# A third PSUM bank for the transposed cross-attention scores of the first two batches

**Profiler page.** How to read it: one execution, slowest core, us unless ns; L and a number is a source line. 1 busy time by engine, 2 the same in 40 slices (tenths; PEclk the granted TensorE clock), 3 DMA queues, 4 the chain that set the end, 5 groups by cost and what they waited for, 6 DMA issues and landing times.

```text
span 519.8 us, 12990 instructions
## 1 busy us (share of the span) xinstructions
PE 480.0 (92%) x4809; PEld 334.1 (64%) x4809; DVE 395.1 (76%) x713; ACT 350.9 (68%) x1058; POOL 199.6 (38%) x264
## 2 busy tenths in 40 slices
PE   5899999999877787799999999999999999999897
PEld 3788888888644333376566675666665766655676
DVE  5799999998844946778878878888788788776352
ACT  1889898998926556666766766667677666556531
POOL 3678686632015412514424335235144243112110
PEclk9999999999999958899999999999999999999999
DMA  5716412110314656556466575475664563420200
GB/s 161 236 42 145 92 30 42 22 34 19 76 38 120 179 127 180 131 148 170 119 158 145 140 183 136 137 188 124 146 172 123 151 179 95 114 75 22 82 11 21
DMA packets 67172, 58.65 MB, mean 113 GB/s; under 512 B 8037, under 2 KB 61605, under 8 KB 67109
## 3 DMA queue, kind: packets, MB, share of 16 engines
q1 hardware_dynamic: 66372, 55.71, 41.4%
q0 software_dynamic: 736, 2.10, 1.8%
HBM read 31.17 MB, written 24.25 MB: 107 GB/s over the span
## 4 chain that ended last, share of the span: by engine, by line
PE 63%; DMA 15%; DVE 6%; ACT 5%; issue 4%; SPq 4%; POOL 2%; DVEq 0%; ACTq 0%
PE bank L583 10%; PE bank L552 8%; PE bank L596 7%; DMA o_dram<-ints 7%; PE score L499 5%; DMA small<-o_dram 4%; PE bank L464 4%; PE score L616 4%; PE bank L641 4%; PE bank L479 3%; PE score L510 3%; PE score L523 3%; PE score L446 2%; ACT wide L885 2%; PE score L583 1%
## 5 line engine op out<-in xcount | busy, mean ns | idle before, releaser
L885 ACT ACTIVATE wide<-bank 128x512 f32<-128x512 f32 x256 | 139.2, 596 | 53.3 <-PE bank L641 52.2
L1169 DVE TENSOR_REDUCE nmax<-score 128x4 f32<-128x1024 f32 x128 | 154.4, 1216 | 17.2 <-PE score L616 16.6
L552 PE MATMUL bank<-wide,va 128*16 128x256 f32 x1024 | 69.1, 402 | 4.3 <-DVE small L1186 1.2
L641 PE MATMUL bank<-qs,turned 56*128 56x256 bf16 x512 | 53.4, 277 | 6.0 <-ACT wide L885 4.0
L616 PE MATMUL score<-turned,qs 56*128 56x256 bf16 x512 | 51.2, 278 | 4.9 <-ACT qs L842 4.1
L583 PE MATMUL bank<-small,w_gate 128*128 128x128 f32 x352 | 50.4, 286 | 4.6 <-DVE mid L1109 3.0
L583 PEld LDWEIGHTS bank<-small,w_gate 128*128 128x128 f32 x352 | 42.6, 191 | 15.2 <-DVE mid L1109 6.2
L596 PE MATMUL bank<-w_down,mid 128*128 128x256 f32 x168 | 46.4, 398 | 3.1 <-DVE mid L1109 3.1
L583 PE MATMUL bank<-small,w_up 128*128 128x128 f32 x352 | 47.9, 279 | 0.0
L552 PEld LDWEIGHTS bank<-wide,va 128*16 128x16 f32 x1024 | 26.9, 99 | 32.3 <-issue 16.5
L1106 DVE SCALAR_TENSOR_TENSOR small<-small,bank 128x256 f32<-128x256 f32 x44 | 18.2, 413 | 38.8 <-ACT small L854 38.8
(11 more groups left out here) (159 smaller groups left out, 960.5 us busy)
## 6 DMA issues: line engine op xcount, KB each, us to landing
o_dram<-ints SPq DMA_DIRECT2D x15, 512.0 KB, 5.5
turned<-k_dram SPq DMA_DIRECT2D x32, 224.0 KB
qs<-q_dram SPq DMA_DIRECT2D x30, 224.0 KB
k_dram<-small SPq DMA_DIRECT2D x16, 384.0 KB, 3.7
q_dram<-small SPq DMA_DIRECT2D x15, 384.0 KB, 3.4
small<-o_dram SPq DMA_DIRECT2D x30, 128.0 KB, 2.7
wide<-in_x SPq DMA_DIRECT2D x16, 128.0 KB
x_all<-small SPq DMA_DIRECT2D x16, 128.0 KB
```

The costliest lines, as they stand in the source:

```text
L552: last = mm(bank[6][32 * g:32 * g + 2 * DH2, s * E:(s + 1) * E], va[n % RING][:, kt, 8 * s + 4 * quad + g, :], prob2[quad][:, g, s, kt * E ...
L641: last = mm(bank[4 + s][:, kt * E:(kt + 1) * E], ks[r][rows, k, kt * P:(kt + 1) * P], qs[r][rows, k, :], start=True, stop=True)
L885: nc.scalar.activation(prob2[quad][:, k % 4, s, :], bank[4 + s][:], ACT.Exp).then_inc(sem("prob2_ready"), 1)
L1169: v.tensor_reduce(nmax2[r].rearrange("p (s k a) -> p k s a", s=2, k=SLOTS)[:, k], score[k % 2].rearrange("p s (a t) -> p s a t", a=2), AX_ ...
```

**Timings so far.**

| | before |
|---|---|
| time, median of 3 runs | 519.6 us (517.48 to 522.32) |
| time of the profiled execution | 521.79 us |
| span of the profiled execution | 519.8 us |
| PE busy | 480.0 us (92%) |
| DVE busy | 395.1 us (76%) |
| ACT busy | 350.9 us (68%) |
| POOL busy | 199.6 us (38%) |
| mean granted TensorE clock | 0.98 of full speed |
| L885, exponentials, 256 of them | 139.2 us busy, 53.3 us idle before them |
| L641, transposed scores, 512 matmuls | 53.4 us busy, 6.0 us idle before them |

**Computes.**

```python
x = x + self_attention(layernorm(x))           # 16 heads, causal over the 16 positions
x = x + cross_attention(layernorm(x), ctx, mask)
x = x + ffn(layernorm(x))                      # 256 -> 704 -> 256, int weights, silu(gate) * up

# cross_attention, per batch b of 16 and head h of 16 (8 channels a head, 256 targets, 256 sources)
dot = einsum('bhdt,bhds->bhts', q, k) / sqrt(8)
dot = mask * dot - (1 - mask) * 1e6
out = einsum('bhts,bhds->bhdt', softmax(dot) * mask, v)
```

**Change tried.** The transposed scores of the first two batches (pairs i = 0 to 15, heads s = 0 and 1) take banks 4, 5 and 7 in turn, by (2i + s) mod 3, and from the third batch on they lie in banks 4 and 5 as before. PE's wait for a free bank goes with it: in the first two batches it asks for the exponential three heads back instead of two.

```diff
+        def turned_bank(i, s):
+
+            return bank[(4, 5, 7)[(2 * i + s) % 3]] if i < 2 * SLOTS else bank[4 + s]
...
                             if kt == 0:
-                                at_least(pe, sem("prob2_ready"), 16 * n + 2 * k + s - 1)
-                            last = mm(bank[4 + s][:, kt * E:(kt + 1) * E], ks[r][rows, k, kt * P:(kt + 1) * P],
+                                at_least(pe, sem("prob2_ready"), 16 * n + 2 * k + s - (2 if n < 2 else 1))
+                            last = mm(turned_bank(SLOTS * n + k, s)[:, kt * E:(kt + 1) * E], ks[r][rows, k, kt * P:(kt + 1) * P],
                                       qs[r][rows, k, :], start=True, stop=True)
...
-                        nc.scalar.activation(prob2[quad][:, k % 4, s, :], bank[4 + s][:], ACT.Exp
+                        nc.scalar.activation(prob2[quad][:, k % 4, s, :], turned_bank(SLOTS * n + k, s)[:], ACT.Exp
                                              ).then_inc(sem("prob2_ready"), 1)
```

**Forecast.** The prediction took PE and ACT taking turns over two banks to bound the first two batches, and PE from 220 us on. Two thirds of 4.0 us idle gave 519.6 - 2.7 = 516.9 us, range 513.0 to 520.4 us (8 in 10).

**Outcome.** Change in run time: -0.51%.

The changed kernel takes 518.1 us (median of 20 runs, 514.78 to 520.6) and the kernel before, in 20 runs beside it, 521.72 us (517.14 to 524.76). The ratio on record is 0.9949, with a 95% interval of 0.9931 to 0.9967: 0.5% faster, or 2.7 us of 521.7. The two medians themselves lie 3.6 us apart, 0.7%. (The kernel before took somewhat longer beside these runs than on three later occasions, where its median was 520.64 to 520.73 us. The mean of the 20 runs, 518.16 us, against that of all its 98 runs, 520.81 us, gives 0.9949 too.) On a later occasion the same two kernels gave 0.9938 (0.9908 to 0.9967).

The account below looks back on a forecast made before the run.

Parts of the forecast that it names:

- within 1%: Whole kernel: the outcome class of a time within 1% of the kernel before, given chance 0.82.
- the idle time: First two batches' transposed scores, 179.5 to 216 us: PE's 4.0 us in 12 bank waits, two thirds removable, about 2.7 us.
- The clock: Around 190 us, granted clock 0.50: denser PE work may restore full level sooner, down to about 513 us.
- the transfer of the maxima: First two batches: PE's wait for this transfer, 1.6 us in two waits, stays and may swallow part of the gain.
- Passing to the end: From 220 us on PE is busy 10.00 of 10 us, so the early gain should reach the end almost whole.
- The strongest way to the other side: Shifted idle times keep the clock low a few microseconds longer, later waits swallow the 2.7 us: about 521 us.

**Why the prediction was right, and which term was off.**

**What was predicted.** A gain of 2.7 us: two thirds of the 4.0 us for which PE stood idle before the first two batches' transposed scores, waiting for ACT to free one of two banks, passed on whole to the end. Predicted 516.9 us from 519.6 us, with "within 1%" as the likeliest outcome.

**What came.** 518.1 us beside 521.72 us in 20 runs each, ratio 0.9949 (0.9931 to 0.9967), so 2.7 us less, or 3.6 us between these medians, and 0.9938 on a second occasion. The direction and the class were right and the size of the difference near. The time itself came 1.2 us above the forecast, because the 519.6 us that it started from, a median of three runs, was 2.1 us below that of the 20. The way to the 2.7 us was not right in its parts, as the next paragraphs say, so that the figure came out so close is partly luck.

**The main cause** is PE's looser wait for a free bank in the first batch, which the third bank allows. With three banks in the first batch alone the ratio was 0.9951 (0.9922 to 0.9979), by the point value all of the gain; with three in the second batch alone it was 0.9992 (0.9964 to 1.0019), next to none. With three banks in turn but the old wait kept it was 0.9979 (0.9955 to 1.0003). These ratios lie only about two standard errors apart, and their intervals overlap. In the traces the stretch from slot 8 to slot 16 took 13.6 us with the looser wait and 16.0 us without it, at an equal 3.5 us of lower clock. The Trainium skill, Perfetto Trace Analysis, section "Matmuls", has the rule that independent groups of matmuls should rotate through different PSUM banks, so that the evacuation of one overlaps the next group's matmuls. The trace agrees as far as the waits go: PE stood still 4.0 us in 12 waits for a bank before, and 2.1 us in 6 after.

**The term that was mis-sized** is the idle time. The prediction took two thirds of 4.0 us, over both batches, for the whole gain. The idle time for a bank fell by 1.9 us, not 2.7, and not where the gain was: from 2.0 to 1.4 us in the first batch, which brought the gain, and from 2.0 to 0.7 us in the second, which brought next to none. What the bank is worth in the stretch from slot 8 to slot 16 lies between 2.4 us (the pair of traces with equal time at the lower clock) and an estimate of 0.3 to 1.0 us (traces in which the clock stayed down for 10 us and more).

**The clock** was kept apart in the prediction, as an effect that might go either way, and what it did stays open. The changed kernel's mean granted clock was 0.9839 in 30 runs, 0.9831 in all 32, against 0.9783 in 78. At 2.1 us for each 0.01, a slope between runs, that would be 1.2 us of the 2.6 us between the mean spans, with 1.5 us at equal clock (1.0 of 2.3 us with all runs). But side by side on one occasion the means were 0.9800 and 0.9791, with all runs counted, and the gain was there (0.9954 by the means of all runs). A kernel with two banks and extra products ahead of the wait had 0.9841 and no measurable gain (0.9988), so a high clock by itself is not enough. In all eleven traces the clock fell somewhere in the stretch from slot 8 to slot 16, for 3.5 to 13.7 us. The Trainium skill, TensorE: Matmul & The Clock Gate, section "A second HAM failure mode: psum-queue depth-cycling", describes a kernel in which PE's short idle times between groups of matmuls, cycling through PSUM banks, make the clock go to and fro between its two levels at a cost in throughput. The traces agree in that the clock goes to and fro between 0.50 and 1.00 here; that fewer short waits keep it up, no run here shows.

**The second batch brought next to nothing.** The prediction named the transfer of the maxima as what might swallow a part. In the traces it was another round trip: the first batch's attention output goes to DRAM and back, DVE stood 2.7 us for that reload, ahead of a row maximum for which PE then stood 2.2 us. This wait is no price of a quicker first batch. A kernel with two banks and extra products, the slowest in the first batch of all, had it too (1.9 and 2.0 us). It shows, with the reload in its old place, wherever the clock was at its full level from slot 16 to slot 24, and the trace before, which had 4.2 us at the lower level there, does not have it. With the reload replaced by loads issued nine slots earlier, that stretch fell from 17.4 to 15.3 us and the kernel measured 0.992 (0.9891 to 0.9948) of the one before; the same early loads with two banks gave 0.9984 (0.9958 to 1.0011). But the reload is not the whole reason that the third bank brought next to nothing there. With the reload in its old place that stretch took 16.9 us both with the third bank in the second batch alone and with it in the first alone; and with the early loads the second batch's third bank was still worth only 0.3 us in that stretch (15.6 against 15.3 us). What sets the pace there in place of the bank was not isolated.

**Passing to the end** was right in the main: at the first product of attention and values in slot 26, 216.85 us before and 213.83 us after, the two traces are 3.0 us apart, and so are their spans. The row that the prediction read as "busy all the time from 220 us on", 10.00 of 10 us, is one of 250 to 260 us; from 225 to 480 us PE is busy 247.50 of 255 us before and 248.03 after, 97%, and nothing was given back there.

**The strongest way to the other side**, about 521 us because the clock stays down longer and later waits swallow the gain, did not come. A later wait of 2.2 us did appear, but the gain was still there at the end.

**What to carry to other kernels.**

When PE and another engine take turns over two PSUM banks, the idle time of PE says where a third bank can act, and not what it is worth. An idle time of 2.0 us in one batch went with all of the gain, by the point values, and an equal 2.0 us in the next with next to none. Before counting on idle time, follow the engines' program order one round trip further: the wait that stood out in the second batch was on an engine (DVE) that the change does not touch, and with it lifted the third bank there shortened its stretch by only 0.3 us. And for gains of half a per cent beside a clock that moves, take many runs, compare the mean granted clock of runs taken side by side, and compare traces only by stretches with equal time at the lower level. One pair of traces showed 4.8 us in one stretch, of which a pair with equal time at the lower level left 2.4 us.

**What the runs showed of the hardware.**

The granted clock did not fall in the same place, nor for as long, in every execution of the same kernel: of two traces of the changed kernel, one ran from 184 to 208 us at full speed and the other had 0.50 from 188 to 192 us. The stretch from slot 8 to slot 16 took 13.6 us in the one, with 3.5 us at the lower level, and 16.6 us in the other, with 10.3 us. A load of 128 KB issued at 204.87 us, while the store and the keys' loads were still under way, took 4.7 us until its reader could start, though it had no store to wait for (DMA share 1.02 and 1.00 in the windows from 204 to 208 us). The same kind of load took 2.5 us in the chain of the changed kernel, where it was issued after the store had landed, and 3.25 us in that of the kernel with the extra products.
